# Closing rows inside the second attention, a scan and own spare rows among the experts, whole loads and one query norm

## The chip, the cores and the metric

The kernel runs on one NeuronCore of a Trainium2 chip. The metric is the device time of one execution in microseconds; the median of three runs of the kernel before is 1716.65 us (1715.93 to 1717.04).

## The reference, cut to what matters

The input x has 16 sequences of 56 rows of 256 numbers (896 rows); the context has 16 times 1500 rows of 128. Four stages follow each other, each adding its result, times a gate, to x:

```python
x = x + tanh(g_xattn[0]) * _L0_xattn_ref(_layernorm(x), ctx, ...)   # attention 1
x = x + tanh(g_ffn[0])   * _L0_ffn_ref(_layernorm(x), ...)          # dense layers
x = x + tanh(g_xattn[1]) * _L1_xattn_ref(_layernorm(x), ctx, ...)   # attention 2
x = x + tanh(g_ffn[1])   * _L1_ffn_ref(_layernorm(x), ...)          # experts
```

Attention 2 has 16 heads of 16; its queries and keys are each normalised per head (`_ln`, an inverse square root for every row and head), and its output goes through `Wo`. The experts: `scores = sqrt(softplus(flat @ router_w.T))`, the best 4 of 32 by `scores + expert_bias` are taken for each row, each chosen expert computes `silu(clip(x wg)) * clip(x wu) @ wd`, and one shared expert of the same form is added for all rows.

## The kernel before, in words

A program for each engine is written out by hand, in blocks; SP issues most transfers, and the order of the lines is the order on each queue. Rows go in 8 tiles of 112 (`NTILE`, `TT`).

`project_queries` loads the weights `wkT` and `wqT` and x, folds the weights (`fold`), normalises and turns x (`turn`), and makes the queries of attention 1. `wqT` comes in a quarter, a quarter and a half, x after the first quarter.

`attend_heads` is attention 2. A prologue loads the first context in three parts of 500 columns, splits it on GpSimd (`split`), normalises the rows (`rn.apply`), turns them (`turn_rows`), makes queries (`make_queries`) and projects keys and values for contexts 0 and 1 (`project`, kept by ACT and DVE). The inverse roots of the first keys and of the queries are made on DVE in three runs (`first_roots`, columns of queries and keys side by side in `var`), the queries are normalised and turned in two halves, the second half inside the first iteration of the loop. Then 36 iterations (`ITERATIONS`) of 12 slots j run a pipeline over 32 units u (context and head group): scores of u, exponentials of u - 1, turning and weighing of u - 2, finishing of u - 3. `project(b, pos)` and the later norms of the keys (`norms`, on GpSimd) lie in the slots too. The result of each unit goes into `qT` (`finish`, counted by `o_done`); unit 31 finishes in iteration 34. Then all semaphores of the block are cleared behind a barrier (`ClearedScope`).

`close_heads` is a block of its own: for each tile two matmuls of `qT` with `Wo`, then DVE adds the gated product to the rows `xs` (L1930) and takes the row statistics (`rn.count`). Meanwhile SP loads the small weights of the experts (`load_small`: router, bias, plan, shared expert).

`mix_experts`: rows are normalised and turned, the logits made (L2122), and DVE works out the choice; ties are counted with five steps of shifted copies and additions (L2335, L2336). Beside this the shared expert runs tile by tile: gate and up (L2129, rows on partitions), copy on ACT, `shared_clip` and `shared_product` on GpSimd with the SiLU between them, a turn (L2138), a copy, the down product (L2142). PE counts the choices (L2159) only after its shared work, since it is in order. Chosen rows are packed in blocks of 128 places, each block of one expert, 59 blocks at the most (`NBLK`). A matmul and L2385 to L2389 give for every place its row (`row_of`); an empty place has sum 0 and is clipped to the first row. GpSimd gathers block by block (L2098), PE turns the block (L2191), multiplies it (L2198), turns (L2205) and multiplies again (L2210), ACT keeps the result (L2280, four buffers) and SP stores it in `y_d` (L2063). At last GpSimd gathers the four results of each row from `y_d` in 32 gathers (L2111), the lowest places first (k = 3 down to 0), each k once the blocks that it needs are stored, and DVE adds them (L2441). Between `row_of` and the first block DVE makes the weights of the results (L2394 to L2399), and the base of the sum from the shared result and x (L2411).

Of the kernel before, what the change touches and what calls it, by code (L numbers as in the profile page):

```python
# [66 lines left out]
def rsqrt(ch, y, v, half_v, t, between=lambda k: None, made=None):  # L67
# [16 lines left out]
    root = dve.scalar_tensor_tensor(y, t, 5.0, y, ALU.add, ALU.mult)  # L84
    if made is None:
        ch.link(root)
    else:
        root.then_inc(made, 1)
# [154 lines left out]
def project_queries(nc, x_in, wqT, wkT, ident_in, ident, cx, qT):  # L243


    with ExitStack() as ctx:
# [21 lines left out]
        w_loaded = [sc.sem(f"w_ld{k}") for k in range(3)]  # L268
# [10 lines left out]
        def _(sp):  # L279
            wq = wqT.rearrange("(h p) d -> p h d", p=HD0)  # L280
            sp.dma_start(wkT_sb[:, :, :], wkT.rearrange("(h p) c -> p h c", p=HD0)).then_inc(w_loaded[0], 16)
            sp.dma_start(wqT_sb[:, 0:H0 // 4, :], wq[:, 0:H0 // 4, :]).then_inc(w_loaded[0], 16)
            sp.dma_start(x[:, :, :], x_in.rearrange("(n p) d -> p n d", p=TT)).then_inc(x_loaded, 16)
            sp.dma_start(wqT_sb[:, H0 // 4:H0 // 2, :], wq[:, H0 // 4:H0 // 2, :]).then_inc(w_loaded[1], 16)
            sp.dma_start(ident[:, :], ident_in).then_inc(id_loaded, 16)
            sp.dma_start(wqT_sb[:, H0 // 2:H0, :], wq[:, H0 // 2:H0, :]).then_inc(w_loaded[2], 16)
# [22 lines left out]
        def _(pe):  # L309
# [22 lines left out]
            for n in range(NFOLD // 2):  # L332
                if n == NFOLD // 4:
                    pe.wait_ge(w_loaded[1], 16)
                fold(n)
# [3 lines left out]
            pe.wait_ge(w_loaded[2], 16)  # L339
# [808 lines left out]
def attend_heads(nc, ctxT_in, hw, hc, rn, dkv_d, x2_d, rows, xs, gate, ident, qT):  # L1148
# [5 lines left out]

    SCALE = float(HD1) ** -0.5
# [22 lines left out]

    def own_keys(pos):

        return KT if pos < NKT - 1 else KT - DCA

    with ExitStack() as ctx:
# [9 lines left out]
        KEYS = slice(NHEAD // 2, NHEAD // 2 + NKT * 2 * GH)  # L1193
        var, k_r = (sc.sb(n, [KT, NKT * 2 * GH + NHEAD]) for n in ("var", "k_r"))
        t1, t2 = (sc.sb(n, [KT, NKT * 2 * GH]) for n in ("n1", "n2"))
# [14 lines left out]
        widths = [("xn", TT, NTILE * D), ("sq", TT, NTILE * D), ("xnT", 128, CH * NT), ("dcaT", DC, B * DCA),  # L1210
                  ("q", TT, NTILE * D), ("x2", TT, NTILE * D), ("dkv", 128, 2 * 2 * HS)]

        def early(name):

# [9 lines left out]
        dcaT = early("dcaT")  # L1224
        s_ps = sc.ps("s", [128, 4, 512])
# [15 lines left out]
        k_begun, k_rooted, first_rooted = sc.sem("k_begun"), sc.sem("k_rooted"), sc.sem("first_rooted")  # L1241
# [214 lines left out]
        def _(pe):  # L1456
# [120 lines left out]
            for f in range(CH):  # L1577
                turn_rows(f)
# [974 lines left out]
```

## Time and profile before

| what | us |
|---|---|
| median of 3 runs | 1716.65 |
| the profiled execution, as timed | 1714.08 |
| its span, first to last instruction | 1712.3 |
| PE busy | 1550.4 |
| DVE busy | 1298.0 |
| ACT busy | 933.4 |
| GpSimd busy | 877.2 |

Times in the views are in us from the start of the span. A view in order of time gives start, length, engine and line, what is written from what, how many, and in brackets how long the engine sat idle before and what ended that. The chain of waits is the chain of work that ended last, followed back to what released each step.

### The profile page before, as it was taken

What the parts mean: (1) busy time and instruction counts of PE and PEld (TensorE: products, weight loads), DVE (VectorE), ACT (ScalarE), POOL (GpSimd) and SP (SyncE); (2) the same over time, 40 slices, a digit from 0 to 9 for tenths busy, and PEclk for the clock granted to TensorE, in tenths of its full rate; (3) what the DMA queues carried; (4) which work ended last, traced back from release to release, by engine and by line L of the source; (5) the groups of instructions that cost most, each with busy time, mean ns of one, the idle gap of its engine ahead of it and who ended that gap; (6) DMA issues with size and microseconds to landing.
All of it is one profiled execution on the core that took longest, in us unless ns stands there. A gap on an engine that the chain in (4) does not pass through costs nothing. (4 is left out here: it accounts for less than half of the span.)

```text
span 1712.3 us, 35227 instructions
## 1 busy us (share of the span) xinstructions
PE 1550.4 (91%) x11991; PEld 1270.2 (74%) x11991; DVE 1298.0 (76%) x3692; ACT 933.4 (55%) x1736; POOL 877.2 (51%) x760
## 2 busy tenths in 40 slices
PE   6899999999999999889876999999999999874994
PEld 6788888888888888788853777777777776652873
DVE  3288888888888888557676888888888888648545
ACT  3355555555555555443134777777777776722542
POOL 2266654444455552000166776777776776003756
PEclk9999999999999999999978999999999999986997
DMA  5632232333322220261020100000100006045675
GB/s 168 195 102 74 74 73 75 92 89 80 87 75 73 80 76 22 84 236 31 22 78 1 39 20 21 21 21 21 39 20 21 21 21 205 2 147 198 167 145 149
DMA packets 93602, 135.38 MB, mean 79 GB/s; under 512 B 13600, under 2 KB 73920, under 8 KB 93344
## 3 DMA queue, kind: packets, MB, share of 16 engines
q1 hardware_dynamic: 83584, 114.02, 22.1%
q0 software_dynamic: 4368, 11.41, 3.3%
q10 hardware_dynamic: 5520, 8.26, 1.3%
q8 instruction: 77, 1.26, 0.3%
q14 instruction: 53, 0.43, 0.1%
HBM read 107.91 MB, written 33.48 MB: 83 GB/s over the span
## 5 line engine op out<-in xcount | busy, mean ns | idle before, releaser
L587 ACT CAST a_pT_hi<-a_t 125x512 fp32r<-125x512 f32 x336 | 175.3, 595 | 277.8 <-PE a_t L536 277.8
L1520 PEld LDWEIGHTS a_t<-ident,a_probs 112*125 112x125 f32 x1536 | 204.9, 188 | 78.3 <-issue 44.9
L635 DVE CUSTOM_DVE_ANT_0 a_probs<-a_s,cx_mask_add 128x500 f32<-128x500 f32 x336 | 216.6, 673 | 48.4 <-issue 48.3
L1520 PE MATMUL a_t<-ident,a_probs 112*125 112x112 f32 x1536 | 239.9, 282 | 8.7 <-ACT a_pT L1652 5.7
L1763 DVE TENSOR_SCALAR_CACHE_REDUCE a_probs<-a_s 112x500 f32<-112x500 f32 (+1 forms) x384 | 234.6, 667 | 7.2 <-PE a_s L1497 6.0
L648 DVE TENSOR_TENSOR a_pT_lo<-a_t,a_pT_hi 125x512 fp32r<-125x512 f32 x336 | 210.9, 683 | 11.7 <-ACT a_pT_hi L587 11.4
L1660 ACT ACTIVATE a_probs<-a_probs,a_row_min 112x1484 f32<-112x1484 f32 x128 | 197.4, 1542 | 0.0
L1652 ACT COPY a_pT<-a_t 125x448 f32<-125x448 f32 x192 | 102.2, 532 | 159.9 <-PE a_t L1520 159.9
L609 ACT ACTIVATE a_probs<-a_probs,a_row_min 128x1500 f32<-128x1500 f32 x112 | 175.6, 1568 | 15.8 <-DVE a_row_min L640 15.8
L42 POOL TENSOR_TENSOR cx_cT_hi<-cx_rawT,cx_ones 128x1500 fp32r<-128x1500 f32 x16 | 43.0, 2688 | 270.9 <-DMA cx_raw<-in_ctx 270.9
L536 PEld LDWEIGHTS a_t<-ident,a_probs 128*125 128x125 f32 x1344 | 163.5, 187 | 11.9 <-ACT a_probs L609 3.6
L175 PE MATMUL a_o_ps<-a_pT_hi,cx_c_hi 125*128 125x512 f32 (+1 forms) x384 | 150.3, 391 | 20.0 <-DVE a_pT_lo L648 20.0
L536 PE MATMUL a_t<-ident,a_probs 128*125 128x128 f32 x1344 | 165.2, 273 | 1.9 <-ACT a_probs L609 1.9
L1351 POOL TENSOR_TENSOR cw_wo<-a_vk 125x1024 f32<-125x1024 f32 x48 | 90.9, 1894 | 98.0 <-DVE a_vk L1731 97.8
L177 PE MATMUL a_o_ps<-a_pT_hi,cx_c_lo 125*128 125x512 f32 (+1 forms) x384 | 140.5, 366 | 0.0
L176 PE MATMUL a_o_ps<-a_pT_lo,cx_c_hi 125*128 125x512 f32 (+1 forms) x384 | 140.4, 366 | 0.0
L175 PE MATMUL a_s<-cx_cT_hi,cx_q_hi 128*128 128x500 f32 x336 | 131.9, 393 | 6.2 <-PEq L140 5.8
L1791 DVE COPY a_pT<-a_t 125x448 f32<-125x448 f32 x192 | 118.1, 615 | 19.8 <-PE a_t L1520 19.4
L176 PE MATMUL a_s<-cx_cT_lo,cx_q_hi 128*128 128x500 f32 x336 | 131.0, 390 | 0.0
L177 PE MATMUL a_s<-cx_cT_hi,cx_q_lo 128*128 128x500 f32 x336 | 130.9, 390 | 0.0
L1731 DVE TENSOR_TENSOR a_vk<-a_kv_ps,hw_bias 125x256 f32<-125x256 f32 x183 | 76.5, 418 | 70.3 <-ACT a_vk L1634 69.1
L1465 PE MATMUL a_kv_ps<-hw_w_hi,a_cT_hi 128*125 128x512 f32 x183 | 90.2, 493 | 27.5 <-DVE a_vk L1731 26.7
(373 smaller groups left out, 3686.6 us busy)
## 6 DMA issues: line engine op xcount, KB each, us to landing
ew_routed<-in_expert_w SPq DMA_DIRECT2D x4, 3072.0 KB, 23.4
cx_rawT<-in_ctxT SPq DMA_DIRECT2D x16, 750.0 KB
cx_raw<-in_ctx SPq DMA_DIRECT2D x16, 750.0 KB
a_rawT<-in_ctxT SPq DMA_DIRECT2D x15, 750.0 KB, 4.2
y_d<-in_expert_w SPq DMA_DIRECT2D x1, 7552.0 KB, 25.8
y_d<-mx_y SPq DMA_DIRECT2D x59, 128.0 KB, 2.8
cx_q_raw<-q_d SPq DMA_DIRECT2D x16, 448.0 KB, 13.8
c_raw<-o_d SPq DMA_DIRECT2D x8, 896.0 KB, 10.2
```

Source lines behind the costliest of these rows:

```text
L175: pe.matmul(out, w_hi, m_hi, start=first, stop=False)
L176: pe.matmul(out, w_hi, m_lo, start=False, stop=False)
L177: return pe.matmul(out, w_lo, m_hi, start=False, stop=last)
L536: mm = pe.transpose(t_ps[f][0:KT, k * RT:(k + 1) * RT], probs[s % 2][:, j * KT:(j + 1) * KT], ident[:, :])
L587: act.copy(pT_hi[unit][:, 4 * f:4 * f + 4, r * RT:(r + 1) * RT], t_ps[f][0:KT, :].rearrange("p (k t) -> p k t", t=RT)).then_inc(turn_hi, 1)
L609: act.activation(probs[s % 2][:, :], probs[s % 2][:, :], ACT.Exp, scale=-1.0, bias=row_min[:, s % 2:s % 2 + 1], accum_out=sums[:, unit, r: ...
L635: ins = dve.tensor_tensor_reduce(probs[s % 2][:, keys], s_ps[c][:, 0:CK], cx.mask_add[p][:, keys], -SCALE, BIG, ALU.add, ALU.min, part_min ...
L648: dve.tensor_tensor(pT_lo[unit][:, 4 * f:4 * f + 4, rows], t_ps[f][0:KT, :].rearrange("p (k t) -> p k t", t=RT), pT_hi[unit][:, 4 * f:4 * ...
L1520: mm = pe.transpose(bank[0:KT, r * TT:(r + 1) * TT], probs[u % 2][:, r, j * KT:(j + 1) * KT], ident[0:TT, 0:TT])
L1660: act.activation(probs[p][:, r, 0:MAIN], probs[p][:, r, 0:MAIN], ACT.Exp, scale=-1.0, bias=row_min[:, p, r:r + 1], accum_out=sums[:, p, r: ...
L1763: dve.tensor_scalar(probs[p][:, r, c * CK:c * CK + end], s_ps[0:TT, r, 0:end], -SCALE, BIG, ALU.mult, ALU.min, accum_out=part_min[:, p, r, ...
L1791: dve.tensor_copy(pT[:, j, :], ring(u + 2, j, 0)[0:KT, 0:ROWS]).then_inc(turn_dve, 1)
```

## The change

It has six parts. (1) `project_queries` loads x first, and `wqT` in two halves. (2) In `attend_heads` the first context is one load; PE makes the bias product first, then three projections, then all four turns of the rows; the first keys are normed by `norms(0)` on GpSimd like the later ones, the queries by one run of `rsqrt` on DVE and turned all together before the loop. (3) `close_heads` is gone: its products are `close(n)` and its additions `add_closed(n)` in slots of iterations 31 to 34 (`CLOSING`); `load_small` is issued at the start of `mix_experts`. (4) The tie counts come from one scan (`tensor_tensor_scan`), the negative absolute value from one operation for two; the shared expert puts its hidden units on partitions, so that the turn and its copy go, and the product of one tile follows the clip of the next. (5) An empty place gets a row of its own, 1 + 7p for partition p (`spare`), with two more DVE operations ahead of `row_of`. (6) The weights of the results and the base are made between the blocks of the loop, one operation a step from step 6 on (`SPARE`).

```diff
 project_queries
+            sp.dma_start(x[:, :, :], x_in.rearrange("(n p) d -> p n d", p=TT)).then_inc(x_loaded, 16)
             sp.dma_start(wkT_sb[:, :, :], wkT.rearrange("(h p) c -> p h c", p=HD0)).then_inc(w_loaded[0], 16)
-            sp.dma_start(wqT_sb[:, 0:H0 // 4, :], wq[:, 0:H0 // 4, :]).then_inc(w_loaded[0], 16)
-            sp.dma_start(x[:, :, :], x_in.rearrange("(n p) d -> p n d", p=TT)).then_inc(x_loaded, 16)
-            sp.dma_start(wqT_sb[:, H0 // 4:H0 // 2, :], wq[:, H0 // 4:H0 // 2, :]).then_inc(w_loaded[1], 16)
+            sp.dma_start(wqT_sb[:, 0:H0 // 2, :], wq[:, 0:H0 // 2, :]).then_inc(w_loaded[0], 16)
...
 attend_heads
+    CLOSING = {(NG - 1, 5): 0, (NG - 1, 10): 1, (NG, 1): 2, (NG, 5): 3, (NG, 9): 4, (NG + 1, 1): 5, (NG + 1, 5): 6, (NG + 2, 5): 7}
...
-            for c in range(NCH):
-                cols = slice(c * CK, (c + 1) * CK)
-                sp.dma_start(rawT[:, cols], ctxT_in[0][:, cols]).then_inc(first_loaded[c], 16)
+            load(0)
...
             split(1, 1)
-            normalise(0, 0)
             square(0, 2)
-            queries(0)
-            normalise(0, 1)
+            pool.wait_ge(consts_set, 4)
+            norms(0)
+            for c in range(NCH):
+                normalise(0, c)
+                if c == 0:
+                    queries(0)
             split(1, 2)
-            normalise(0, 2)
...
+            def close(n):
+
+                pe.wait_ge(o_done, 4 * (n + 1))
+                if n == 0:
+                    pe.wait_ge(k_kept, NKT * B)
+                wait(pe, closed_added, n)
+                for c in range(CH):
+                    mm = pe.matmul(kv_ps[0:TT, 0:D], qT[:, c, n * TT:(n + 1) * TT], hc.wo[:, c, :],
+                                   start=(c == 0), stop=(c == CH - 1))
+                mm.then_inc(closed, 1)
...
+            query_variances(1)
+            ch.settle()
+            ch.link(dve.tensor_scalar(qv, qv, RSQRT / HD1, EPS_HEAD * RSQRT, ALU.mult, ALU.add))
             sum_squares(0, 2)
-            for pos in range(2, AHEAD):
+            begin_norms(0)
+            rsqrt(ch, qr, qv, qt1, qt2)
+            for h in range(2):
+                qh = q[:, 4 * h:4 * h + 4, :].rearrange("p n (h e) -> p n h e", e=HD1)
+                rh = qr[:, h * NHEAD // 2:(h + 1) * NHEAD // 2].rearrange("p (n h a) -> p n h a", n=4, a=1)
+                dve.tensor_tensor(qh, qh, rh.broadcast_to([TT, 4, H1, HD1]), ALU.mult).then_inc(q_normed, 4)
+            for pos in range(AHEAD):
                 keep_keys(1, pos)
...
+            def add_closed(n):
+                if n == 0:
+                    dve.wait_ge(hc.rows_loaded, 16)
+                dve.wait_ge(closed, n + 1)
+                dve.scalar_tensor_tensor(xs[:, n, :], kv_ps[0:TT, 0:D], gate[:, 2:3], xs[:, n, :], ALU.mult, ALU.add
+                                         ).then_inc(closed_added, 1)
+                rn.count(dve, xs, n, closed_added, counted, averaged)
...
 mix_experts
+            ew.load_small(sp)
             ew.load_routed(sp)
...
-            for t in range(NTILE):
-                shared_clip(t)
-                shared_product(t)
+            for t in range(NTILE + 1):
+                if t < NTILE:
+                    shared_clip(t)
+                if t > 0:
+                    shared_product(t - 1)
...
-                for c in range(CH):
-                    mm = pe.matmul(gu_ps[t % 2][0:TT, 0:HIDE], xnT[:, c, t * TT:(t + 1) * TT],
-                                   ew.shared[:, c * HIDE:(c + 1) * HIDE], start=(c == 0), stop=(c == CH - 1))
+                for part in range(2):
+                    for c in range(CH):
+                        first = c * HIDE + part * I
+                        mm = pe.matmul(gu_ps[t % 2][:, part * TT:(part + 1) * TT], ew.shared[:, first:first + I],
+                                       xnT[:, c, t * TT:(t + 1) * TT], start=(c == 0), stop=(c == CH - 1))
...
-            a, b = tie, cnt
-            for w in (1, 2, 4, 8, 16):
-                ch.done(dve.tensor_copy(b[:, :, 0:w], a[:, :, 0:w]))
-                ch.link(dve.tensor_tensor(b[:, :, w:E], a[:, :, w:E], a[:, :, 0:E - w], ALU.add))
-                a, b = b, (cnt2 if b is cnt else cnt)
...
+            dve.wait_ge(consts_made, 6)
+            ch.link(dve.tensor_tensor_scan(cnt[:, :, :].rearrange("p n e -> p (n e)"), go_on[:, :, :].rearrange("p n e -> p (n e)"),
+                                           tie[:, :, :].rearrange("p n e -> p (n e)"), 0.0, ALU.mult, ALU.add))
...
+            ch.link(dve.scalar_tensor_tensor(spare[:, :], found[:, :], 0.0, plan[:, plan_columns("spare")].broadcast_to([128, NBLK]),
+                                             ALU.is_equal, ALU.mult))
+            ch.link(dve.tensor_tensor(found[:, :], found[:, :], spare[:, :], ALU.add))
...
+                if s == SPARE:
+                    weighted()
+                k, part = divmod(s - SPARE - 1, 3)
+                if 0 <= k < TOPK:
+                    if part == 0:
+                        equals(k)
+                    elif part == 1:
+                        own_weight()
+                    else:
+                        shares(k)
+                if 0 <= s - SPARE - 1 - 3 * TOPK < NTILE:
+                    add_shared(s - SPARE - 1 - 3 * TOPK)
```

## Rows read from the trace of the kernel before

**Rows 1.** The page's first section: busy us (share), instructions

```profile
PE 1550.4 (91%) x11991; PEld 1270.2 (74%) x11991; DVE 1298.0 (76%) x3692; ACT 933.4 (55%) x1736; POOL 877.2 (51%) x760
```

**Rows 2.** GpSimd in order of time, 1560 to 1713

```profile
1577.34 1.16 POOL L2098 DMA_INDIRECT mx_xg<-xn_d,mx_row_of  x1 [17.96 <-DVE mx_row_of L2389]
...
1586.42 1.67 POOL L2098 DMA_INDIRECT mx_xg<-xn_d,mx_row_of  x1 [0.30 <-issue]
...
1663.47 0.18 POOL L2107 TENSOR_TENSOR mx_pool_note<-ew_plan 1x1 f32<-1x1 f32 x1 [11.45 <-DMA y_d<-mx_y]
...
1703.61 0.93 POOL L2111 DMA_INDIRECT mx_yg<-y_d,mx_place_of  x1 [0.30 <-issue]
```

**Rows 3.** The chain of waits, 1500 to 1713: start, us, what

```profile
1648.27 12.10 DMA y_d<-mx_y
```

**Rows 4.** DMA issues, 1590 to 1640: count, us to landing

```profile
mx_tables<-xn_d,mx_row_of POOLq DMA_INDIRECT x20, 3.5
```

**Rows 5.** DMA issues, 1641 to 1661

```profile
mx_xg<-xn_d,mx_row_of POOLq DMA_INDIRECT x5, 11.8
```

**Rows 6.** Stores of block results, 1594 to 1638: ns, first and last start

```profile
L2063 SPq DMA_DIRECT2D y_d<-mx_y x27: 319/320/333, 1594.2 to 1636.6; - x27
...
DMA to landing us min/median/max: 2.4/2.8/3.1
```

**Rows 7.** DVE in order of time, 1572 to 1600

```profile
1576.03 0.19 DVE L2388 TENSOR_SCALAR mx_found<-mx_found 128x59 f32<-128x59 f32 x1
...
1584.03 3.23 DVE L2411 SCALAR_TENSOR_TENSOR mx_base<-mx_base,gate,cw_wo 112x256 f32<-112x256 f32 x8
1587.30 0.42 DVE L2417 TENSOR_SCALAR mx_gu<-mx_gu_ps 128x256 f32<-128x256 f32 x1
```

**Rows 8.** DVE in order of time, 1455 to 1592

```profile
1527.81 2.67 DVE L168 TENSOR_SCALAR mx_xn<-cw_wo,rn_mv 112x256 f32<-112x256 f32 x8
...
1539.23 1.75 DVE L2307 RECIPROCAL mx_p<-mx_p 112x256 f32<-112x256 f32 x1
...
1555.60 0.33 DVE L2335 COPY mx_cnt<-mx_tie 112x8 f32<-112x8 f32 x1
...
1558.17 0.28 DVE L2336 TENSOR_TENSOR mx_cnt<-mx_cnt 112x128 f32<-112x128 f32 x1
...
1559.69 0.42 DVE L2341 TENSOR_TENSOR mx_keep<-mx_keep,mx_tie 112x256 bf16<-112x256 f32 x1
```

**Rows 9.** GpSimd in order of time, 1440 to 1578

```profile
1539.43 1.07 POOL L2081 TENSOR_SCALAR mx_gu<-mx_gu 112x256 f32<-112x256 f32 x1 [12.74 <-ACT mx_gu L2238]
...
1557.38 1.12 POOL L2081 TENSOR_SCALAR mx_gu<-mx_gu 112x256 f32<-112x256 f32 x1 [0.46 <-PE mx_h_ps L2138]
```

**Rows 10.** PE in order of time, 1488 to 1594

```profile
1529.33 3.42 PE L880 MATMUL mx_t_ps<-ident,mx_xn 112*128 112x112 f32 x16 [5.30 <-DVE mx_xn L168]
...
1561.21 0.38 PE L2159 MATMUL mx_t_ps<-mx_ones,mx_keep 112*32 112x1 bf16 x8
```

**Rows 11.** Iteration 31: length, busy PE, PEld, DVE, ACT, GpSimd, clock

```profile
1474.30:1491.10 16.80, 14.89 (x204) 10.35 (x200) 12.21 (x39) 10.95 (x20) 1.10 (x4) 1.00 0.00 1
```

**Rows 12.** DMA issues of the whole run: the plan

```profile
ew_plan<-in_plan SPq DMA_DIRECT2D x1, 301.5 KB, 4.0
```

**Rows 13.** DMA queues, 1525 to 1583: packets, MB, share

```profile
q1 hardware_dynamic: 4160, 12.58, 54.9%
```

**Rows 14.** DVE in order of time, 838 to 935

```profile
853.86 7.79 DVE L168 TENSOR_SCALAR a_probs<-cw_wo,rn_mv 112x256 f32<-112x256 f32 x8
```

**Rows 15.** PE in order of time, 872 to 960

```profile
908.06 0.76 PE L1465 MATMUL a_kv_ps<-hw_w_hi,a_cT_hi 128*125 128x512 f32 x1 [7.09 <-DVE a_vk L1731]
...
915.33 2.02 PE L1497 MATMUL a_s<-a_k_full,a_q_pair 32*112 32x500 f32 x8
```

**Rows 16.** GpSimd in order of time, 838 to 940

```profile
927.34 0.51 POOL L1362 TENSOR_TENSOR a_n<-a_var,a_consts 125x192 f32<-125x192 f32 x1 [1.76 <-DVE a_k_r L1749]
```

**Rows 17.** All engines in order of time, 0 to 60

```profile
19.14 1.73 PE L327 MATMUL pq_fold<-ident,pq_x 112*128 112x112 f32 x8 [5.39 <-DVE pq_wqk_lo L394]
```

More of the change, by code:

```diff
@@ L64, with rsqrt @@
 RSQRT = 64.0 / 9.0
-def rsqrt(ch, y, v, half_v, t, between=lambda k: None, made=None):
+def rsqrt(ch, y, v, half_v, t, between=lambda k: None):
     dve = ch.eng
@@ L83, in rsqrt @@
     between(3)
[L84 to L88, printed above, removed]
+    ch.link(dve.scalar_tensor_tensor(y, t, 5.0, y, ALU.add, ALU.mult))
 def layer_norm(ch, xn, x, stats, mv, rs, tmp1, tmp2, rows, ready):
@@ L267, in project_queries @@
         x_loaded, id_loaded = sc.sem("x_ld"), sc.sem("id_ld")
-        w_loaded = [sc.sem(f"w_ld{k}") for k in range(3)]
+        w_loaded = [sc.sem(f"w_ld{k}") for k in range(2)]
         dve_steps, xn_ready = sc.sem("dve_steps"), sc.sem("xn_ready")
@@ L1412, in _ @@
                 pool.memset(consts[:, k:k + 1], value).then_inc(consts_set, 1)
-            for cols in (slice(0, KEYS.start), slice(KEYS.stop, KEYS.stop + NHEAD // 2)):
-                pool.memset(var[:, cols], 1.0).then_inc(consts_set, 1)
             for c in range(NCH):
@@ L1588, in _ @@
             mm.then_inc(bias_made, 1)
+            for pos in range(3):
+                project(0, pos)
+            turn_tokens(pe, None, xn, xnT, [s_ps[:, 0, :], s_ps[:, 1, :]], ident, xn_ready, xn_turned, xn_kept, xn_kept)
             pe.wait_ge(dca_loaded, 16)
@@ L1598, in _ @@
                 project(1, pos)
-            for f in range(CH):
-                turn_queries(f)
+            turn_tokens(pe, None, q, qT, [s_ps[:, 0, :], s_ps[:, 1, :]], ident, q_normed, q_turned, q_turn_kept, q_turn_kept)
             for pos in range(2, AHEAD):
@@ L1624, in _ @@
                         weigh(t - 2, WEIGH_SLOTS.index(j))
+                    if (t, j) in CLOSING:
+                        close(CLOSING[t, j])
         @block.scalar
@@ L1700, in _ @@
                 keep_values(1, pos)
-            for f in range(CH):
-                scale_queries(f)
+            turn_tokens(None, act, q, qT, [s_ps[:, 0, :], s_ps[:, 1, :]], ident, q_normed, q_turned, q_turn_kept, q_turn_kept,
+                        hw.q_affine)
             for pos in range(2, AHEAD):
@@ L1841, in _ @@
             dve.tensor_scalar(hw.bo[:, :], hw.bo[:, :], gate[:, 2:3], None, ALU.mult).then_inc(bias_kept, 1)
+            for pos in range(3):
+                keep_keys(0, pos)
             for k in range(2):
@@ L1895, in _ @@
                         keep_keys(projected, pos)
[L1896 to L1932 removed]
+                    if (t, j - 1) in CLOSING:
+                        add_closed(CLOSING[t, j - 1])
 SLOT = 128
@@ L1940 @@
 NPICK = NTILE * TOPK
-PLAN = {"before": TT, "experts_before": NTILE * E, "experts_to": E, "place": SLOT, "block": NBLK, "base": NTILE, "ahead": 1, "full": 7}
+PLAN = {"before": TT, "experts_before": NTILE * E, "experts_to": E, "place": SLOT, "block": NBLK, "base": NTILE, "ahead": 1, "full": 7, "spare": 1}
 ROUND = 12582912.0
@@ L2523 @@
     plan[:, plan_columns("full")] = SLOT * np.arange(7)
+    plan[:, plan_columns("spare")] = np.arange(1, NT, NT // SLOT)[:SLOT, None]
     arrays = {
```

261 lines of the change are left out of this document (76 added, 185 removed).

## The prediction

> **What bounds the kernel now.** I read the page's first section first. PE is busy 91% of the span [rows 1], so over most of it work saved on another engine is worth nothing; a change away from PE pays only where PE waits. The reader should therefore look for the idle stretches of PE, and the view by time gives four: the start, the prologue of attention 2, the end of attention 2 with the router, and the experts' tail. In the tail the bound is GpSimd. It issues 59 gathers from 1577.34 on, then sits idle 11.45 us until 1663.47, and issues 32 more, the last from 1703.61 to 1704.54; the span ends at 1712.3, 7.8 us later [rows 2]. The 59 end at 1663.47 - 11.45 = 1652.02, so they take 74.68 us, 1.27 each; the 32 take 41.1 us, 1.28 each. The idle wait is for stores of block results: in the chain one store takes 12.10 us [rows 3], where the 27 stores before took 2.4 to 3.1 [rows 6]. In the same stretch the gathers of the last blocks land 11.8 us after their issue, against 3.5 us earlier [rows 4, 5].
>
> **Why those are slow.** I worked the routing out from the reference: 44 of the 59 blocks are filled, and the other 15, with 2048 spare places more in the filled ones, are empty places. Before, every empty place reads row 1 of the rows in memory, so a whole empty block is 128 reads of one row. The gathers that got slow are those of the last blocks, the empty ones. I take it that many reads of one place are served one after the other and hold up the stores that share the transfer engines with them.
>
> **Tail, spare rows.** With a row of its own for each partition no gather reads one row 128 times, so gathers land in 3.5 us and stores in 2.8 throughout. Let G be the start of the first gather. GpSimd ends the 59 at G + 74.7. The first 8 of the 32 need blocks to 35, the next 8 blocks to 43, the rest no later one (from the same routing and the rounding of the waits). The first clip of the loop is at 1587.30 [rows 7], G + 9.96; the store seen first at 1594.2 is the second block's, and the pace is (1636.6 - 1594.2)/26 = 1.63 us [rows 6], so the first store is at 1592.6, 5.3 us after its clip. Once the weights and the base no longer stand before the loop, DVE waits for PE: I take the first clip at G + 7.8 (gather, turn, two products, estimate; the end on one side is G + 9.96). Then the first store is at G + 13.0, and block 35 is stored at 13.0 + 35 x 1.63 + 2.65 = G + 72.7, before GpSimd asks for it. GpSimd starts the first 8 at about G + 75.2 and asks for block 43 at G + 85.3; that is stored at 13.0 + 43 x 1.63 + 2.65 = G + 85.8, a wait of 0.5. The other 24 gathers, 30.7 us with their notes, end at about G + 116.5, and the 7.8 us behind them give G + 124.2. Before it was 1712.3 - 1577.34 = 134.96. **Tail: -10.8 us.** DVE is no bound: its loop ends at about G + 104.3, and 24 of its 32 additions by 0.41 are over at G + 114.1, before the last gathers land.
>
> **Tail, operations moved into the loop.** 21 of them, 8 by 0.40 (3.23 for 8, rows 7) and the others like the clip's 0.42. DVE has two clips of 0.42 in each block of 1.63 us, so 0.80 us are free, and one more operation a block fits: nothing. If the cover were gone they would cost 21 x 0.42 = 8.8 us. Row 1586.42 shows that there is something to fear: a gather of 1.67 us instead of 0.93 to 1.16, while DVE adds up the base [rows 2, 7]. It is one in ten beside such operations, so I leave it out of the sum and take it as a rival. The Trainium skill ("SBUF — State Buffer", section "SBUF: two separate sides") says that a DVE operation with two SBUF inputs and GpSimd hold their shared port as an exclusive lock, so that the later one stands still; by that the moved operations would cost up to the rival's time, and this row agrees once.
>
> **Spare rows, their own price.** Two small DVE operations on 128 x 59 before `row_of`, like that of 0.19 [rows 7]: **+0.4** (0.3 to 0.9).
>
> **Ties and shared expert.** The count of choices on PE is at 1561.21 [rows 10], behind PE's shared work. The clips of the shared expert on GpSimd come at 1539.43 and, the eighth, at 1557.38 [rows 9]: 17.95/7 = 2.56 us a tile, clip, SiLU, product one after the other. With the product a tile late the SiLU is hidden, and GpSimd has only clip and product, some 1.5 us with gaps; with the copies on ACT I take 1.95: 7 x 0.6 = 4.3 us sooner. On DVE the ten tie operations run from 1555.60 to 1558.45, and the last one on `keep` ends at 1560.11 [rows 8]. One scan over 112 x 256 lies between an ordinary operation of this size, 0.42, and the reciprocal's 1.75 [rows 8]; I take 0.6 to 0.85, nearer the ordinary one, since it is one add and one multiplication for each element. The absolute value saves 0.3. So `keep` is ready 2.5 us sooner, 1557.6 by the old times, while PE comes free at 1561.2 - 4.3 = 1556.9. The later of both counts, and 1557.6 - 1561.2 is **-3.6** (range -4.3 to -1; with the scan at 1.75, -2.7). The Trainium skill ("DVE: opcode table, instruction layouts, handler registers and perf-mode slots", section "6. Datapath and trigger behaviour") has a scan, whose step reads its own last result, at half throughput; by an estimate from that it is twice 0.42, 0.85, inside what I took, and by it the sum is the same.
>
> **Closing in the loop.** Before, the last result of attention 2 is followed by a block of its own, then the roots, then the normalised rows from 1527.81 in 2.67 us [rows 8]; PE starts the router's turns at 1529.33 after 5.30 us idle [rows 10]. After, seven of the eight tiles are closed in the loop. Each is about 0.67 us of PE and 1.06 of DVE. Iteration 31 has 16.80 - 14.89 = 1.91 us of PE idle and 4.59 of DVE [rows 11], the later ones more, so they mostly fit; I put 3 us on them (0 to 7.7, all of it unhidden with its waits). The last close costs 2.2, clearing the semaphores behind the barrier 1.1, and the roots can start at about 1520.4. But something new stands in the way: the small weights (router, bias, plan) are now issued only when `mix_experts` starts, at about 1521.3, and the plan took 4.0 us to land [rows 12], so PE gets its first product at 1525.3. 1525.3 - 1529.33: **-4** (range -7 to +1). Late next are these loads, not DVE.
>
> **Prologue of attention 2.** On GpSimd the first split starts later by the longer landing of a whole load, about 1.5 us. For that DVE's normalising of rows, 7.79 us [rows 14] beside GpSimd's splits against 2.67 for the same eight alone [rows 8], comes through sooner. The first keys no longer wait for DVE's three runs of roots but for GpSimd's eleven small operations like that of 0.51 [rows 16], with their gaps some 6.7 us; PE is idle longer before the loop and starts it about 4 us late. Inside the loop the stall of 7.09 us at 908.06 goes, and with it the late turning of queries ahead of the scores at 915.33 [rows 15]. I reckon these scores at about 909, so -6; for the many steps at once I take **-4** (range -9 to +4: the late start alone).
>
> **Start.** PE's turn of x waited 5.39 us until 19.14 for DVE [rows 17], which had to normalise x. x now lands about 5 us earlier, but the folds start about 5 us later, after one half instead of a quarter of the weights, and PE is the bound from there: **-1** (-3 to +3).
>
> **The sum.** -10.8 + 0.4 - 3.6 - 4 - 4 - 1 = -23.0 us. The profiled execution was timed at 1714.08 with a span of 1712.3; the median of the runs is 1716.65, 2.57 above it, and I set the difference against the median: **1693.6**, in round numbers 1693.5.
>
> **The rivals.** (a) The stall in the tail has another cause and stays: then the tail gives 2.2 us alone (the earlier loop), 1702. For it: before, the empty places in filled blocks too read row 1, and those gathers landed in 3.5 us. Against it: it begins just where the empty blocks do. Here also lies the case that own rows don't do what they should. Chance 0.12. (b) The moved DVE operations stop GpSimd, 21 x 0.42 = 8.8: 1702, 0.08. (c) The prologue gets longer, +4 for -4: 1701.5, 0.14; for it speaks that PE has nothing to do before the loop until the one query norm is made. (d) More than forecast: prologue -9 and closes for nothing: 1685, 0.04. (e) **The other side**, slower: the small loads are now issued beside the routed weights, 12.58 MB that hold 54.9% of the transfer engines' time over 58 us [rows 13], 31.8 us. If plan and bias came in only behind them, PE's first product would be at 1521.7 + 31.8 = 1553.5 instead of 1525.3, 28 us more: 1722. It decides against the change once they land over 23 us later than 4.0; below, it only eats the gain. They are issued first, which speaks against it: 0.04. The forecast has the rest, 0.58.
>
> **Chances and range.** About 0.2% (3.4 us) is what a measurement of this kernel tells from no change. Faster by more: all but (e) and a tail of sums, 0.94; within it 0.02; slower 0.04. The range takes in (a) to (d) but for their corners, and the unknown costs of the closes and of the prologue: 1683 to 1705.
>
> **What would show it.** In the profile after: gathers of the last blocks landing in about 3.5 us, and the wait before L2107 gone or near 0.5 us, else (a). Gathers in the loop at 0.95 us, else (b). The 7.09 us before L1465 gone and the second unit's scores near 909 less the start's gain, else (c). PE's wait before L880 ended by a load rather than by DVE, some 7 to 8 us after the last result. The shared clips under 2 us apart, the scan between 0.42 and 1.75. The prediction is wrong above all if the first gather comes less than 8 us earlier than 1577.34, or if the tail behind it is not near 124 us.

## The result, and the profile after

The changed kernel takes 1686.81 us (median of 4 runs, 1685.78 to 1687.95) where the kernel before takes 1716.29 in the runs beside it: the ratio is 0.9827 (95% interval 0.9812 to 0.9842), 29.7 us less by the ratio. The forecast was 1693.5, 23 us less. The profiled execution has a span of 1684.0 us against 1712.3, 28.3 less.

The largest term first. GpSimd in order of time in the changed kernel, 1558 to 1690; these rows answer [rows 2]:

```profile
1559.59 1.17 POOL L2018 DMA_INDIRECT mx_xg<-xn_d,mx_row_of  x1 [17.46 <-DVE mx_row_of L2300]
...
1633.74 0.19 POOL L2027 TENSOR_TENSOR mx_pool_note<-ew_plan 1x1 f32<-1x1 f32 x1
...
1645.02 0.29 POOL L2027 TENSOR_TENSOR mx_pool_note<-ew_plan 1x1 f32<-1x1 f32 x1 [1.23 <-DMA y_d<-mx_y]
...
1675.31 0.93 POOL L2031 DMA_INDIRECT mx_yg<-y_d,mx_place_of  x1 [0.30 <-issue]
```

The wait of 11.45 us before the results are gathered is gone; 1.23 us is left at the second eight gathers. The gathers that read rows for the last blocks land as fast as all others (DMA issues, 1608 to 1632, count and us to landing; before 11.8, [rows 5]):

```profile
mx_xg<-xn_d,mx_row_of POOLq DMA_INDIRECT x12, 3.2
mx_tables<-xn_d,mx_row_of POOLq DMA_INDIRECT x8, 2.9
```

The gathers in the loop keep their length (the tile's own view: min, median and max in ns; before, one took 1.67 us, [rows 2]), so the operations moved beside them do them no harm (the 24 gathers into `mx_tables` have the same median, 949):

```profile
L2018 POOL DMA_INDIRECT mx_xg<-xn_d,mx_row_of x35: 945/949/1166, 1559.6 to 1632.8; - x35
```

PE in order of time around the router, for [rows 10]:

```profile
1503.89 1.12 PE L1537 MATMUL a_kv_ps<-cw_wvT,qT 128*112 128x256 f32 x4 [1.04 <-DVE qT L1759]
1512.38 3.45 PE L873 MATMUL mx_t_ps<-ident,mx_xn 112*128 112x112 f32 x16 [7.37 <-DMA ew_plan<-in_plan]
1516.45 6.18 PE L2042 MATMUL mx_h_ps<-ew_router,mx_xnT 128*112 128x32 f32 x32 [0.62 <-ACT mx_xnT L882]
...
1543.02 0.34 PE L2074 MATMUL mx_t_ps<-mx_ones,mx_keep 112*32 112x1 bf16 x8
```

The first row is the last close, the only one outside the loop's shadow. The second is the router's first turn, released by the plan's load as forecast. The third had not been forecast: the 32 router products take 6.18 us, where they took 3.72 before (PE in order of time, before):

```profile
1533.38 3.72 PE L2122 MATMUL mx_h_ps<-ew_router,mx_xnT 128*112 128x32 f32 x32 [0.62 <-ACT mx_xnT L889]
```

DVE in order of time for [rows 8]:

```profile
1522.67 0.42 DVE L2211 COPY mx_s<-mx_h_ps 112x256 f32<-112x256 f32 x1 [10.71 <-PE mx_h_ps L2042]
...
1540.57 0.69 DVE L2244 TENSOR_TENSOR_SCAN mx_cnt<-mx_go_on,mx_tie 112x256 f32<-112x256 f32 x1
...
1542.45 0.42 DVE L2249 TENSOR_TENSOR mx_keep<-mx_keep,mx_tie 112x256 bf16<-112x256 f32 x1
```

Now the span by stages, each ended by the row named, in both profiled executions. This is the table against which the sum of the prediction is held.

| stage, to | before | after | difference | forecast |
|---|---|---|---|---|
| first scores of attention 1 | 71.51 | 67.64 | -3.9 | -1 |
| start of attention 2 (last root step, L84) | 853.65 | 849.16 | -0.6 | 0 |
| roots of context 1 on GpSimd | 927.34 | 917.80 | -5.0 | -4 |
| last result of attention 2 (DVE, `qT`) | 1513.79 | 1503.57 | -0.7 | +3 |
| router's first turn on PE | 1529.33 | 1512.38 | -6.7 | -7 |
| logits on DVE | 1537.13 | 1522.67 | +2.5 | 0 |
| count of choices on PE | 1561.21 | 1543.02 | -3.7 | -3.6 |
| first gather | 1577.34 | 1559.59 | +0.4 | +0.4 |
| end of the span | 1712.3 | 1684.0 | -10.6 | -10.8 |
| sum | | | -28.3 | -23.0 |

A stage's difference is the change of its length: the third row, for instance, is (917.80 - 849.16) - (927.34 - 853.65). The forecast of -4 for closing in the loop is split here into the +3 put on the loop and the -7 behind it.

### The profile page after: what moved, and what is told of

Same layout as the page of the kernel before. It is cut to its first block and busy times, and to the rows that moved or that the text cites. A ratio compares the mean times of both kernels' runs of the same rounds, so it can differ in the third digit from the quotient of the medians.

```text
span 1684.0 us, 35236 instructions
## 1 busy us (share of the span) xinstructions
PE 1538.6 (91%) x12015; PEld 1268.4 (75%) x12015; DVE 1285.1 (76%) x3666; ACT 930.6 (55%) x1728; POOL 883.7 (52%) x771
## 5 line engine op out<-in xcount | busy, mean ns | idle before, releaser
L641 DVE TENSOR_TENSOR a_pT_lo<-a_t,a_pT_hi 125x512 fp32r<-125x512 f32 x336 | 210.9, 683 | 11.4 <-ACT a_pT_hi L580 11.1
L1518 PEld LDWEIGHTS a_o_ps<-a_pT,a_vk 125*32 125x32 f32 x3072 | 69.2, 109 | 54.6 <-DVE a_o_own L1757 23.8
```

The lines of the kernel that those rows point to most:

```text
L641: dve.tensor_tensor(pT_lo[unit][:, 4 * f:4 * f + 4, rows], t_ps[f][0:KT, :].rearrange("p (k t) -> p k t", t=RT), pT_hi[unit][:, 4 * f:4 * ...
```

## The experiments

Twelve kernels, each timed beside the kernel before. Theories and rivals are in the texts on record. Differences are ratio minus one times the median of before.

**One part alone.** b_start: the diff of `project_queries` as shown ahead of the prediction.

> The kernel before with part (1) of the change alone: x first, the query weights in two halves. Theory: the 3.9 us by which the first scores of attention 1 came earlier in the changed kernel (71.51 to 67.64) are TensorE's clock; before, it was idle 5.39 us ahead of the turn of x and the granted clock fell to 0.5 right there, so folds and turns ran slowly; with x first it has no idle wait and keeps full clock. Then this kernel is 3.9 us faster and its first 64 folds take about 9.5 us in sum, against 11.2 before. Rival, as I forecast: the order alone is worth 1 us, the other 3 came from elsewhere: then it is 1 us faster.

Measured: ratio 0.9985 (0.9970 to 1.0001), -2.6 us; the interval just takes in no change, so the timing alone decides nothing here. In the profile the first scores of attention 1 come at 67.21, 4.3 us sooner, the theory's size. The first 64 folds, before and in this kernel (PE in order of time; the length of a run, the idle time before it):

```profile
11.70 2.05 PE L314 MATMUL pq_fold<-pq_wkT,pq_wqT 128*128 128x128 f32 x16 [1.24 <-DMA pq_wqT<-in_wqT]
...
20.66 5.36 PE L314 MATMUL pq_fold<-pq_wkT,pq_wqT 128*128 128x128 f32 x32
```

```profile
11.53 5.85 PE L313 MATMUL pq_fold<-pq_wkT,pq_wqT 128*128 128x128 f32 x32 [11.53 <-DMA pq_wqT<-in_wqT]
17.21 0.93 PE L326 MATMUL pq_fold<-ident,pq_x 112*128 112x112 f32 x8
17.98 3.75 PE L313 MATMUL pq_fold<-pq_wkT,pq_wqT 128*128 128x128 f32 x32
```

With the first sixteen, 3.79 us, the folds take 11.2 us before and 9.6 here, and the first turn 0.93 us instead of 1.73 [rows 17]. The granted clock stands in the same stretch of 2 us at 0.50 before and at 1.00 in the changed kernel (length, busy time of PE, its weight loads, DVE, ACT and GpSimd, clock):

```profile
20.00:22.00 2.00, 2.00 (x12) 2.00 (x11) 1.34 (x3) 1.06 (x2) 0.00 (x0) 0.50 0.36 109
```

```profile
20.00:22.00 2.00, 2.00 (x22) 2.00 (x20) 1.77 (x3) 1.39 (x4) 0.00 (x0) 1.00 0.39 117
```

The very first folds are slow in both (before, sixteen take 3.79 us and the next sixteen 2.05), though the clock's record stands at 1.00 there; why isn't shown.

Of the 4.3 us, 1.6 do not reach the first gather, which is only 2.7 us sooner (1574.64): the router's products took 6.18 us in this execution too, although the work around them is that of before:

```profile
1524.68 3.42 PE L877 MATMUL mx_t_ps<-ident,mx_xn 112*128 112x112 f32 x16 [5.29 <-DVE mx_xn L168]
1528.73 6.18 PE L2119 MATMUL mx_h_ps<-ew_router,mx_xnT 128*112 128x32 f32 x32 [0.62 <-ACT mx_xnT L886]
```

b_prologue:

```diff
-            for c in range(NCH):
-                cols = slice(c * CK, (c + 1) * CK)
-                sp.dma_start(rawT[:, cols], ctxT_in[0][:, cols]).then_inc(first_loaded[c], 16)
+            load(0)
...
+            norms(0)
...
+            rsqrt(ch, qr, qv, qt1, qt2)
```

> The kernel before with part (2) alone: first context as one load, the first keys normed on GpSimd, one run of roots for the queries. Theory: it gives here what the changed kernel shows between the start of attention 2 and its steady loop, about 5 us (the roots of context 1 on GpSimd at 927.34 come at about 922). The chain: the stall of 7.09 us ahead of the projection in the first iteration goes, one of 9.4 us ahead of the turning of the queries comes. Rival: the prologue as such gives nothing or costs up to 4 us (the late start of the loop), and the gain came from the earlier start of the whole: then 0 to +4 us.

Measured: 0.9974 (0.9962 to 0.9986), -4.5 us. The roots of context 1 begin at 923.24, 4.1 us sooner (about 5 was expected) with the start of attention 2 unmoved (853.69), and the last result at 1508.30, 5.5 sooner. The theory holds, the rival falls. The first gather is only 3.4 us sooner (1573.98): the router's products took 6.18 us here too.

b_close: the closing diff (`CLOSING`, `close`, `add_closed`) and `load_small` moved.

> The kernel before with part (3) alone: rows closed in the loop, the small weights loaded at the start of the experts' block. Theory: the seven closes in the loop cost under 1 us, the router's first turn comes 6 to 7 us sooner after the last result of attention 2, its wait ended by the load of the plan, and 2.5 us of that is given back, since TensorE is idle longer and the logits run at 1.2 GHz (6.2 us for the 32 products against 3.7): the first gather comes 4.3 us earlier and the kernel is 4.3 us faster. Rival: the closes lengthen the loop by up to 7.7 us, the net is -1 to +3 us.

Measured: 0.9960 (0.9944 to 0.9976), -6.9 us; in its profile the first gather comes 3.3 us sooner (1574.01), where 4.3 was expected. That execution's span is 1711.7 us, only 0.6 less than before, since GpSimd waits longer in the tail (12.86 and 1.16 us at the first two notes); the timed 6.9 comes from the medians of many executions, and this one profile doesn't account for it. The loop is not longer: from the roots of context 1 to the last result 587.12 us (926.18 to 1513.30) against 586.45. So the closes are free. PE in order of time (the count), and DVE (the choice that it counts):

```profile
1557.88 0.37 PE L2154 MATMUL mx_t_ps<-mx_ones,mx_keep 112*32 112x1 bf16 x8
```

```profile
1554.08 0.42 DVE L2336 TENSOR_TENSOR mx_keep<-mx_keep,mx_tie 112x256 bf16<-112x256 f32 x1
```

The choice is ready at 1554.50 and is counted 3.4 us later, since PE is not through with the old shared expert (its last product starts at 1557.03). Before, that gap was 1.1 us (1560.11 to 1561.21). So parts 3 and 4 can give more together than apart.

b_spare:

```diff
+            ch.link(dve.scalar_tensor_tensor(spare[:, :], found[:, :], 0.0, plan[:, plan_columns("spare")].broadcast_to([128, NBLK]),
+                                             ALU.is_equal, ALU.mult))
+            ch.link(dve.tensor_tensor(found[:, :], found[:, :], spare[:, :], ALU.add))
...
+    plan[:, plan_columns("spare")] = np.arange(1, NT, NT // SLOT)[:SLOT, None]
```

> The kernel before with part (5) alone: an empty place reads a row of its own instead of row 1. Theory (many reads of one row are served one after the other): gathers of the last blocks land in about 3.5 us instead of 11.8, stores in about 2.8, GpSimd's wait of 11.45 us falls to about 0, since block 35 is stored before it asks; the second eight gathers wait some 2.7 us for block 43, because the weights still stand before the loop; in all -8.2 us, two small DVE operations of 0.4 counted in. Rival (the stall has another cause, for instance traffic of stores and gathers together): wait unchanged, +0.4 us.

Measured: 0.9958 (0.9937 to 0.9979), -7.2 us. GpSimd in order of time, the two notes:

```profile
1651.40 0.18 POOL L2107 TENSOR_TENSOR mx_pool_note<-ew_plan 1x1 f32<-1x1 f32 x1
...
1664.15 0.18 POOL L2107 TENSOR_TENSOR mx_pool_note<-ew_plan 1x1 f32<-1x1 f32 x1 [2.44 <-DMA y_d<-mx_y]
```

The first wait is gone, the second is 2.44 where 2.7 was expected, and the last gathers land in 3.1 us. Two DVE operations on 128 x 59 take the stall away: it was the one row. The interval reaches from -3.6 to -10.8 us and takes in the -8.2 expected.

b_scan and b_shared: the scan for the ten tie operations alone, and the shared expert alone. Neither has the single operation for the negative absolute value (0.3 us in the prediction).

```diff
-            for w in (1, 2, 4, 8, 16):
-                ch.done(dve.tensor_copy(b[:, :, 0:w], a[:, :, 0:w]))
-                ch.link(dve.tensor_tensor(b[:, :, w:E], a[:, :, w:E], a[:, :, 0:E - w], ALU.add))
+            ch.link(dve.tensor_tensor_scan(...))
```

> The kernel before with the scan for the ten tie operations alone. Theory: the scan takes 0.7 us as in the changed kernel, and the choice is ready about 2.2 us sooner, but TensorE counts only after the shared expert, so the count and the first gather don't move: 0 us. Rival: the count waits for the choice, -2.2 us.

> The kernel before with the shared expert's hidden units on partitions, and the product a tile late, alone. Theory: TensorE is through with the shared expert about 4 us sooner, and then the choice, ready at 1560.11 in the profile of before, is what the count waits for: the first gather 1.1 us sooner where the logits ran at 2.4 GHz, up to 3 us where they did not, since only TensorE's part suffers from the low clock; -1 to -3 us. Together with the scan -3.7, more than 0 and -1.1 apart. Rival: the shared expert is not what holds TensorE: 0.

Measured: scan 1.0004 (0.9991 to 1.0018), shared expert 0.9990 (0.9978 to 1.0001). PE's count in b_scan comes 24.36 us after the logits (1535.26 to 1559.62), in b_shared 22.65 (1538.03 to 1560.68), before 24.08, after the change 20.35. In b_shared the row says who is late now:

```profile
1560.68 0.35 PE L2156 MATMUL mx_t_ps<-mx_ones,mx_keep 112*32 112x1 bf16 x8 [2.51 <-DVE mx_keep L2334]
```

So by the count +0.3 and -1.4 apart, -3.7 together, as expected: the two paths meet at the count, and cutting one gives no more than its lead over the other. Both timings alone are inside their noise.

**Between one row and 128.** a_eight_rows is the changed kernel with

```diff
-    plan[:, plan_columns("spare")] = np.arange(1, NT, NT // SLOT)[:SLOT, None]
+    plan[:, plan_columns("spare")] = np.repeat(np.arange(1, NT, TT), SLOT // NTILE)[:, None]
```

> The changed kernel, but the empty places read 8 rows between them (16 partitions share one), not 128: a value between one row for all and a row for each. Theory (reads of one row are served one after the other): 16 reads of one row instead of 128 leave under 1 us of the 8.3 us by which gathers were late before (11.8 against 3.5): within 1 us of the changed kernel, the last gathers land in 3.1 to 4.1 us. Rival (few distinct rows are enough to lose, whatever the share of each): the stall comes back in good part, +4 to +9 us.

Measured: 1686.70 us, 0.9825 (0.9807 to 0.9844), as the changed kernel; the last gathers land in 3.4 to 3.9 us. Eight rows do as well as 128. Sixteen reads of one row at a time cost nothing visible; 128 of the same row, block after block, cost the stall. Where between 16 and 128 it begins, and what in the memory or the queues makes such reads slow, no run shows.

**The operations in the loop.** a_weights_before makes weights and base before the loop, as it was.

```diff
+            weighted()
+            for k in range(TOPK):
+                equals(k)
+                own_weight()
+                shares(k)
+            for t in range(NTILE):
+                add_shared(t)
+            ch.settle()
             for s in range(1, NBLK + LAG):
```

> The changed kernel with the weights of the results and the base made before the loop again. Theory: the first clip comes 3.3 us later after the first gather (9.96 instead of 6.6), GpSimd's wait for block 43 grows from 1.2 us to 2.4 (as in the kernel with spare rows alone, whose time from the first gather to the last is 117.1 us against 115.7): +1.4 us. Rival (the operations in the loop stop GpSimd): their going gives back as much or more, 0 or less.

Measured: 1689.49 us, 0.9843 (0.9826 to 0.9860), 2.7 us more than the changed kernel by the ratios' midpoints, whose intervals overlap; but against a_eight_rows, timed in the same session, the four runs lie apart (1688.98 to 1690.85 against 1684.52 to 1687.38). The direction is the theory's, its size (+1.4) too small: the first clip is 11.1 us after the first gather (1571.56), and GpSimd waits twice:

```profile
1638.44 0.18 POOL L2027 TENSOR_TENSOR mx_pool_note<-ew_plan 1x1 f32<-1x1 f32 x1 [2.75 <-DMA y_d<-mx_y]
...
1650.12 0.18 POOL L2027 TENSOR_TENSOR mx_pool_note<-ew_plan 1x1 f32<-1x1 f32 x1 [1.38 <-DMA y_d<-mx_y]
```

**The low clock at the router.** Three kernels, each from the changed one. a_warm keeps PE busy with products that nobody reads, WARM1 = 10 behind the last close and WARM2 = 40 ahead of the wait for the plan:

```diff
+            for k in range(WARM1):
+                pe.matmul(s_ps[:, k % 2, 0:128], ident[:, :], ident[:, :], start=True, stop=True)
...
+            for k in range(WARM2):
+                pe.matmul(gu_ps[k % 2][:, 0:128], ident[:, :], ident[:, :], start=True, stop=True)
```

> The changed kernel with 10 products of the identity with itself (128 x 128, no reader) on TensorE behind the last close and 40 more ahead of its first wait in the experts' block, so that it is busy while it waits for the plan. Theory: the 20 us at a granted clock of 0.5 from 1507 on come from TensorE's idle wait; kept busy it runs the 32 router products in 3.7 us instead of 6.2 (1512.38 to 1522.67 becomes 7.8 us instead of 10.3), the first gather comes 2.5 us sooner, and the kernel is 2.5 us faster than the changed one. Rival: the low clock has its own rhythm here (two kernels with the closing block of old, b_start and b_prologue, ran the router in 6.18 us too, behind busy stretches): then the products stay slow and nothing is gained, 0; if the added products last past the plan's landing at the low clock, up to +2 us.

a_early_small loads router, bias and plan in the last iterations of attention 2, into the space of the raw context (some buffers of the experts move for it, which is not shown in the cut below); a_early_warm does both, with 18 for 40:

```diff
             hc.load_rows(sp)
+            sp.wait_ge(split_done, NCH * B)
+            small.load(sp)
             sp.wait_ge(hc.filled, 16)
```

> The changed kernel with router weights, bias and plan loaded in the last iterations of attention 2, into the space of the context rows that are through by then (some buffers of the experts' block move to other free space for it); the shared expert's and the routed weights as before. Theory: TensorE's first wait of 7.37 us, ended by the plan at 1512.38, is then ended by the first normalised rows at about 1509.7: the first gather 2.7 us sooner, -2.7 us. Rival: the load is not what counts, since the low clock that follows lasts to the same point in time: the router's products lie at the low clock for a longer part, and 0 to 1 us are left of it.

> Both: small weights early, and TensorE busy with 10 and 18 idle products. Theory: the two gains add up, -5.2 us against the changed kernel, first gather near 1554.4. Rival (low clock by its own rhythm): only the -2.7 of the load or less.

The busy time of each engine and the granted clock (the column behind GpSimd's, 1.00 is 2.4 GHz, 0.50 is 1.2) in stretches of 2 us, in the changed kernel:

```profile
1504.00:1506.00 2.00, 1.01 (x4) 0.52 (x4) 0.92 (x3) 0.00 (x0) 0.00 (x0) 1.00 0.00 0
...
1508.00:1510.00 2.00, 0.00 (x0) 0.00 (x0) 1.76 (x10) 0.00 (x0) 0.00 (x0) 0.50 0.48 40
...
1518.00:1520.00 2.00, 2.00 (x12) 2.00 (x13) 0.00 (x0) 0.00 (x0) 0.00 (x0) 0.50 1.01 389
```

and in a_warm:

```profile
1509.00:1511.00 2.00, 2.00 (x21) 2.00 (x20) 1.76 (x9) 0.00 (x0) 0.00 (x0) 1.00 0.40 38
...
1519.00:1521.00 2.00, 1.38 (x14) 1.13 (x12) 0.00 (x0) 0.97 (x2) 0.00 (x0) 1.00 1.03 418
```

In the changed kernel the clock falls while PE is idle, about 2 us behind the last close, and stays at 0.50 until about 1527 although PE is busy from 1512.4 on. With products that nobody reads the clock stays up until the router is through, and it takes 3.33 us. It falls all the same right behind it, although PE was busy from 1503.9 on with no wait longer than 1.14 us:

```profile
1525.00:1527.00 2.00, 2.00 (x12) 2.00 (x10) 1.81 (x2) 0.39 (x2) 0.96 (x1) 0.50 1.05 413
```

The kernel gains nothing: 1686.73 us, 0.9830 (0.9805 to 0.9855). PE in order of time in a_warm:

```profile
1504.91 2.39 PE L1597 MATMUL a_s<-ident 128*128 128x128 f32 x20
1508.44 9.17 PE L2043 MATMUL mx_gu_ps<-ident 128*128 128x128 f32 x80 [1.14 <-PEq L136]
1517.45 0.93 PE L873 MATMUL mx_t_ps<-ident,mx_xn 112*128 112x112 f32 x8
...
1520.34 3.33 PE L2049 MATMUL mx_h_ps<-ew_router,mx_xnT 128*112 128x32 f32 x32 [0.62 <-ACT mx_xnT L882]
```

Each product is 0.23 us and shows as two records; 40 of them last until 1517.4, 5 us past the plan, and the ten behind the close hold the barrier up by 1.1 us. I had given them half of their length. What the clock gave, they took.

a_early_small: 1685.36 us, 0.9817 (0.9793 to 0.9842), not told apart from the changed kernel; by its profile 1.2 us of the expected 2.7 (last result to first turn 7.35 us instead of 8.54), with the router's products still at 6.18. The wait is now DVE's:

```profile
1512.80 3.42 PE L873 MATMUL mx_t_ps<-ident,mx_xn 112*128 112x112 f32 x16 [6.18 <-DVE mx_xn L164]
```

PE asks for four normalised tiles, not for one, so DVE is late by four operations of 0.33 us next; the expectation had counted one.

a_early_warm: 1682.96 us, 0.9808 (0.9784 to 0.9833), the fastest of all, 32.9 us less than before and some 3 us less than the changed kernel by the ratios; the intervals of the two overlap. In its profile the logits are on DVE 16.0 us after the last result, in the changed kernel 18.8. All of it is the clock's: the first turn comes 8.64 us after the last result (8.54 in the changed kernel), so the early load gives nothing that shows here, and the two gains don't add up as expected. The router's products are only part of the way at full clock, since it falls again while PE is busy (PE in order of time, and the stretch behind):

```profile
1515.58 4.46 PE L2061 MATMUL mx_h_ps<-es_raw,mx_xnT 128*112 128x32 f32 x32 [0.62 <-ACT mx_xnT L882]
```

```profile
1519.00:1521.00 2.00, 2.00 (x11) 2.00 (x11) 0.89 (x3) 0.01 (x1) 0.00 (x0) 0.50 1.05 397
```

The added products again end late (the turn starts at 1512.68, and DVE had four tiles at about 1512), so some of it is still there to be had. That wasn't tried.

**The start once more.** a_quarters is the changed kernel with x first and the query weights in a quarter, a quarter and a half.

```diff
-            sp.dma_start(wqT_sb[:, 0:H0 // 2, :], wq[:, 0:H0 // 2, :]).then_inc(w_loaded[0], 16)
+            sp.dma_start(wqT_sb[:, 0:H0 // 4, :], wq[:, 0:H0 // 4, :]).then_inc(w_loaded[0], 16)
+            sp.dma_start(wqT_sb[:, H0 // 4:H0 // 2, :], wq[:, H0 // 4:H0 // 2, :]).then_inc(w_loaded[1], 16)
```

> The changed kernel with x first but the query weights in a quarter, a quarter and a half. Theory: TensorE's folds begin some 2 us earlier (about 9.3 instead of 11.33) but wait for the second quarter, and it is a bound only in sum; queries are ready 0 to 2 us earlier if the clock stays full: -1 us (0 to -2). Rival: an idle wait between the quarters makes the granted clock fall again, as before the change, and it costs 2 to 4 us.

Measured: 1685.07 us, 0.9819 (0.9796 to 0.9843); by the profile the first scores come at 66.10, 1.5 us sooner than in the changed kernel. The rival's price was not paid: the clock's record stays at 1.00 over the folds, and the second 32 take 3.75 us as in b_start (the first 32 take 6.35). The timed difference to the changed kernel is inside the intervals.

## Why the prediction was right, and where it was short

The measured time lies in the range and 6.7 us under the forecast, nearer to rival (d), 1685 with a chance of 0.04, than to 1693.5. Half of (d) came true: the closes cost nothing. The other half, a prologue of -9, did not.

**Tail: right in mechanism and size.** -10.8 forecast, -10.6 measured. The stall came from 128 reads of one row: with own rows it is gone in b_spare, with eight rows for all as well. The part that the earlier loop has in it was put at 2.2 us and measured 2.7 (a_weights_before). Rival (a) is out, and rival (b) too: the gathers in the loop have a median of 949 ns, and moving the operations back costs time. Inside the sum two errors cancel: the first clip comes 6.6 us after the first gather, not 7.8, and the first store 6.2 us after the clip, not 5.3, so that it is at 12.8 us where 13.0 was forecast. GpSimd asks for block 43 1.1 us earlier than forecast, so it waits 1.23 us and not 0.5, until 85.4 us after the first gather (85.8 forecast).

**Spare rows' own price** +0.4, measured +0.4 (16.13 to 16.57 us from count to first gather).

**Ties and shared expert**: -3.6 forecast, -3.7 measured, with the scan at 0.69 us (0.6 to 0.85 taken) and both paths ending together: PE's shared work at 1542.88, the choice at 1542.87. One sign failed: the clips of the shared expert are 2.17 us apart (1524.94 to 1540.12 for seven), not 1.95 and not under 2. It cost nothing, since PE's path still ends together with DVE's. With the scan at 1.75 the term would have been -2.5, not the -2.7 of the prediction. That only both together give it is shown by b_scan and b_shared.

**Closing in the loop: the sum right by two errors.** The closes were put at 3 us and are free, although a close takes PE more than the 0.67 us written there (1.12 in L1537 above): in b_close the loop is 0.7 us longer, in the changed kernel 0.7 shorter. The wait behind the last result was put at -7 and is -6.7. The step that failed is one that was missing: I took the router's products at their old length, but PE is idle for 7.37 us ahead of them, and they then run at 1.2 GHz, +2.5. a_warm shows that without the idle wait the clock holds through the router. It does not show that the wait is the only cause: in a_early_warm the clock fell inside the router's products with PE busy, and in b_start they took 6.18 us behind the same wait that led to 3.72 before. The forecast of -4 met -4.9.

**Prologue**: -4 forecast, -5.0 measured in the changed kernel and -4.5 timed alone. The late start of the loop is there (first scores of the loop at 899.06 against 899.29, though attention 2 starts 4.5 us sooner), and the two places that would show the gain are as forecast: the wait of 7.09 us in the first iteration is gone, and the second unit's scores come at 905.86, 909 less the start's gain. The price was a wait of 9.40 us before the queries are turned, in part since DVE and GpSimd got in each other's way. PE, DVE (L84, a step of the roots, 0.29 before; L1809, the product with the roots) and GpSimd (L1359, a step of `norms` beside L1809, 0.51 for the same line at 923.30) in order of time in the changed kernel:

```profile
887.80 1.76 PE L873 MATMUL a_s<-ident,a_probs 112*128 112x112 f32 x8 [9.40 <-DVE a_probs L1809]
```

```profile
885.59 0.63 DVE L84 SCALAR_TENSOR_TENSOR a_probs<-a_probs 112x128 f32<-112x128 f32 x1
886.33 2.94 DVE L1809 TENSOR_TENSOR a_probs<-a_probs 112x1024 f32<-112x1024 f32 x2
```

```profile
888.27 1.36 POOL L1359 TENSOR_TENSOR a_n<-a_n,a_consts 125x192 f32<-125x192 f32 x1
```

The Trainium skill ("SBUF — State Buffer", section "SBUF: two separate sides") says that a DVE operation with two SBUF inputs and a GpSimd operation that reads SBUF exclude each other at their shared port. Here the trace agrees in that first DVE's steps and then GpSimd's take about twice their time; what I had feared for the tail happened in the prologue, where I had not looked.

**Start: the term that was most wrong.** -1 forecast, -3.9 measured. The step "PE is the bound from there" had the order of things right: the folds start at 11.33, as I said. But I carried their old lengths over. Before, PE waited 5.39 us for DVE, the clock fell, and 32 folds took 5.36 us and the first turn 1.73; with no such wait they take 3.75 and 0.93. In b_start the order alone gives 4.9 us of later start against 6.6 us of waits gone (1.24 and 5.39), -1.8, near the forecast; the shorter products give another -2.4. The row of 5.36 was in the same view as [rows 17], and the two lengths of one and the same work (2.05 us for 16 folds, 5.36 for 32) would have told it.

**The whole against its parts.** The single parts add up to -2.6 - 4.5 - 6.9 - 7.2 + 0.7 - 1.7 = -22.2, with the 2.7 of the earlier loop -24.9, where the whole gives -29.7. The intervals of the parts are 4 to 7 us wide each, so the remainder of 4.8 is only partly to be named: some 2.3 of it is the scan with the shared expert (-3.7 for -1.4, with 0.3 for the absolute value), and the closes with the new shared expert can give up to 2 more (the gap of 3.4 us in b_close, less the 1.4 that b_shared has already). A third reason is in the profiles of b_start, b_prologue and b_close: with the stall still there, GpSimd's wait grew to 13.30, 12.68 and 12.86 us from 11.45, so that 1.2 to 1.9 us of a gain ahead of it did not pass; and each of the three ran the router at the low clock, which the whole pays once. Why the wait grew isn't shown.

## What to carry to other kernels

Give a gather's unused places rows of their own, or a few between them; one common row looks harmless until a whole block of it comes. Where two engines meet at one point, price both paths before cutting one. And where a change takes an idle wait of TensorE away or makes one, price the products behind it at both clocks: the same products stand in the trace at either. Keeping TensorE busy moved the low clock here, and did not abolish it.

## What the runs showed of the hardware that was not expected

- 128 reads of one row in memory per gather landed in 11.5 to 12.8 us (medians of the last five gathers, in the kernel before and in five of its parts), 128 reads of 8 rows in 3.4 to 3.9, of 128 rows in 2.9 to 3.8. With the first, the store in the chain of waits took 12.10 us (the slowest in b_close 14.0); with the others it took 2.33 (changed kernel), 2.26 (b_spare) and 2.19 (a_eight_rows).
- The granted clock behind an idle wait stayed at 0.50 for 20 us in the changed kernel, most of them busy. In b_start it stayed there for 13 us, and in before for 3.4 at the same place with the same waits (5.30 and 5.29 us idle); what decides between the two isn't settled by these runs. It also fell behind stretches without such a wait: in a_warm after the router (0.50 at 1525 to 1527), in a_early_warm inside it (0.50 at 1519 to 1521).
- The scan over 112 x 256 took 0.69 us, 1.6 times an ordinary operation of that size (0.42), where the rule that the prediction cites from the Trainium skill ("DVE: opcode table, instruction layouts, handler registers and perf-mode slots", "6. Datapath and trigger behaviour") would make it twice, by the estimate made there; 0.69 has in it whatever part of an operation does not grow with its size, so half throughput is not refuted.
